# Latent attention: both sums of a pair in one PSUM bank, the turned outputs copied ahead of the cast; linear attention: bias rows loaded with the weights, another order of sums

## The chip, the cores and the metric

One Trainium2 chip, a program on 8 cores. The batch has four members; cores 2b and 2b + 1 both compute member b in full, with no exchange between cores. The metric is device microseconds of the slowest core, the median of several executions.

## The reference, cut to what matters

`x` is (4, 128, 128): 128 latent tokens of width 128 for each member. Six stages follow one another, each added to `x` behind a layer norm. The change touches the first two.

Latent cross attention: 2048 context tokens and the 128 latents themselves are the keys (17 tiles of 128), 16 heads of 64, with normalised queries and keys:

```
kv_in = concat([layernorm(ctx), latents], 1);  q = latents @ Wq;  k, v = split(kv_in @ Wkv)
q, k  = rmsnorm(q, qn_g), rmsnorm(k, kn_g)
out   = softmax(q @ k.T * 64**-0.5, masked) @ v;   x = x + out @ Wout + bout
```

Linear attention, then its feed-forward, in one residual:

```
q, k, v = src @ Wq + bq, src @ Wk + bk, src @ Wv + bv;  q, k = elu(q) + 1, elu(k) + 1
o  = (q @ (k.T @ v)) / (q @ sum(k) + 1e-6)            # for each of 16 heads
x1 = layernorm(src + o @ Wo + bo);  out = layernorm(x1 + gelu(x1 @ W1 + b1) @ W2 + b2)
```

The local transformer (6 layers) and three late stages come after and aren't touched.

## The kernel before, in words

Each stage is one function with a block in which every engine has its own hand-written list of instructions; the engines meet only through semaphores, and an instruction list is executed in order. At the end of a stage all engines meet before the next begins.

**Latent attention (`latent_cross_attention`).** First the context tiles are projected, normalised and turned (up to 91 us). Then the loop runs over 8 pairs of heads (`p`) and 5 units each (`c`; four units of 4 key tiles, the last of 1 tile), 40 units `u`. For unit `u`:

- TensorE, `score`: mask and shift product (L572) and scores (L576) into bank pair 0/1 or 2/3, in turn. A "rough score" in bf16 for the next pair (L552, banks 4 and 5) stands in units 0 (chunks 0 and 1), 1 (chunk 2) and 2 (chunks 3 and 4); VectorE takes its maxima (L864), and each rough score waits for the maxima of the one before.
- ScalarE, `exponent` (L736) into `prob`, then `keep_prob` (L743), the cast to f16, the high half of the probabilities.
- VectorE, `keep_low` (L878), and GpSimd (L499): the low halves of the even and the odd head.
- TensorE, `gather` (L602), two units behind the score: for each key tile and each head three f16 matmuls, which add probabilities times tokens. The even head's sum (129 columns, the last of them the sum of probabilities) lies in bank 6 and the odd one's in bank 7, for every pair. So the first gather of pair `p` waits until both sums of pair `p - 1` were read out: VectorE takes the reciprocals (L883) and the odd sum times its reciprocal (L887) in unit 1, ScalarE the even one (L747), behind the cast of unit 1.
- `turn_gathered` (L612) turns both in unit 3, ScalarE copies them as `o_T` (`keep_out_turned`, L751) in unit 3 behind the cast, `value` (L619) multiplies by the value weights in unit 4, VectorE copies that in unit 0 or later (L891).
- In unit 4 ScalarE also copies the next pair's shift (`keep_shift`, L727, twice), for which the next pair's first mask product waits.

TensorE's order in a unit is: score, first rough score, turning, value, gather of two units ago, second rough score. The last pair (p = 7) has no rough scores.

SP's list in this stage: context, weights, mask, then, behind the penalty rows, ten small mask-row transfers and the weights of the linear stage (`LinearWeights.load`, L141 to L147, issued from 53 to 65 us). SP issues nothing more until the next stage.

**Linear attention (`linear_attention`).** SP begins with the bias rows of key and value, each spread over 128 partitions (L1034, L1035), then the constants and two layers of weights of the transformer. TensorE: warming matmuls (L1054), the turned source (L1058), key projection in halves (L1080), query half 0 (L1067), value half 0 (L1062), query half 1, the sum k.T @ v of pairs 0 to 2 (`sum_up(0)`, L1075), value half 1, `sum_up(1)` and `sum_up(2)`, four warming matmuls (in fp32, so eight records), numerators (L1100), turning (L1108), output (L1113), feed-forward. VectorE adds the key row (L1176), the value row (`keep_value`, L1179), the query features (`query_feature`, L1186), keeps half of each sum (`keep_sums`, L1190; ScalarE keeps the other half at L1155, behind the exponents of the query, L1151), then for each group of pairs the denominators and the output (L1210 to L1212).

Of the kernel before, what the change touches and what calls it, by code (L numbers as in the profile page):

```python
# [22 lines left out]
F32 = mybir.dt.float32  # L23
BF16 = mybir.dt.bfloat16
F16 = mybir.dt.float16
U8 = mybir.dt.uint8
# [7 lines left out]
B = 1  # L34
# [92 lines left out]
class LinearWeights:  # L127
# [145 lines left out]
def latent_cross_attention(nc, io, g):  # L273
# [27 lines left out]
    with ExitStack() as ctx:  # L301
# [17 lines left out]
        maskb = s.sb("maskb", [P, CTX], U8)  # L319
# [11 lines left out]
        gain_rows = s.sb("gain_rows", [P, 2, DH])  # L331
# [7 lines left out]
        kn = p_T[:].rearrange("p r a e n -> p (r a e n)").bitcast(F32)[:, 0:2 * INNER].rearrange("p (a n) -> p a n", a=2)  # L339
# [4 lines left out]
        mask_rows = s.sb("mask_rows", [P, NG, P])  # L344
        mask_T = s.sb("mask_T", [P, NG, P], BF16)
# [3 lines left out]
        x_halves = s.sb("x_halves", [P, KT, 2, D + 2], F16)  # L349

# [3 lines left out]
        bound, over = s.sb("bound", [P, 2, D + 1]), s.sb("over", [P, D])  # L354
# [3 lines left out]
        own_rows = s.sb("own_rows", [P, 2, D])  # L358
        lat_n = s.sb("lat_n", [P, B, D])
# [22 lines left out]
        summed, rsum_ready, o_even, o_odd, o_turned, oT_ready, v_ready, att_ready = (s.sem(n) for n in  # L382
            ("summed", "rsum_ready", "o_even", "o_odd", "o_turned", "oT_ready", "v_ready", "att_ready"))
# [14 lines left out]
        def half(e):  # L398
            return slice(e * DH, (e + 1) * DH)

# [13 lines left out]
        def _(sp):  # L414
# [5 lines left out]
            sp.dma_start(maskb[:], mask(slice(0, 1))).then_inc(mask_in, 16)  # L420
# [16 lines left out]
        def _(pool):  # L437
# [31 lines left out]
            nc.gpsimd.memset(mask_rows[:], 1.0).then_inc(shift_set, 1)  # L469
            for b in range(B):  # L470
                for t in range(NT + 1):
# [11 lines left out]
                    if t == TABLE_AT:  # L483
                        pool.wait_ge(mask_in_rows, 16 * 10)
                        nc.gpsimd.tensor_copy(mask_T[:], mask_rows[:]).then_inc(mask_set, 1)
# [5 lines left out]
                nc.gpsimd.tensor_tensor(xn[:, CT, :], lat[:, 0, :], over[:], ALU.mult).then_inc(xn_ready, 1)  # L491
# [11 lines left out]
        def _(pe):  # L503
# [84 lines left out]
            def gather(u):  # L588
# [1751 lines left out]
```

## Time and profile before

| what | value |
|---|---|
| runs before (us) | 518.93, 502.41, 503.61; median 503.61 |
| profiled execution | 502.95 us; span of its slowest core, core 3: 501.1 us |
| spans of cores 0 to 7 (us) | 500.7, 496.1, 497.3, 501.1, 496.0, 495.5, 499.4, 496.8 |
| granted clock, cores 0 to 7 | 0.971, 0.981, 0.971, 0.964, 0.977, 0.983, 0.974, 0.977 |
| busy on core 3 | TensorE 436.6 us (87%), VectorE 307.7 (61%), ScalarE 280.2 (56%), GpSimd 178.1 (36%) |
| latent loop on core 3 | first score 91.2 us; first mask product of two pairs in a row: 138.01 and 153.64, so 15.63 a pair; last gather over at 217.1 |
| linear stage on core 3 | first instruction 221.7, last 254.0 |
| key projection's start, and the two bias additions | core 3: 224.54, 226.70 and 228.33; core 0: 223.93, 227.53 and 228.14 |

Times are microseconds from the span's start unless marked ns. A line of the timeline is: start, duration, engine, line, operation, output<-input, shapes, count, and in brackets how long the engine had been idle and what ended that. PE is TensorE's matmuls, PEld its weight loads (which run beside them), DVE VectorE, ACT ScalarE, POOL GpSimd, SPq the queue that issues transfers. A matmul in fp32 leaves two records. The durations of merged matmuls overlap, so their step is shorter than the duration of one. The granted clock is TensorE's, as a share of 2.4 GHz.

### The profile page before, as it was taken

To read this page: it belongs to the slowest core of one execution; us is meant where nothing else is said; L and a number is where in the kernel's file an instruction comes from. 1 tells how busy PE (TensorE), PEld (TensorE's weight loads), DVE (VectorE), ACT (ScalarE), POOL (GpSimd) and SP (SyncE) were. 2 spreads that over 40 slices of the span, in tenths; PEclk is the share of its full clock that TensorE was granted. 3 is DMA by queue.
4 is the path that set the end of the run, shared out by engine and by line. 5 is a ranking of instruction groups with operands and counts; after the bars stand their busy time and mean duration, and the time that the engine had idled before them with its cause. 6 is when DMAs were issued, how large, how long until landed. Compare 5 with 4: busy or idle time off the path is not lost. (4 is left out here: it accounts for less than half of the span.)

```text
span 501.1 us, 9417 instructions; the slowest of 8 cores (495.5 to 501.1 us)
## 1 busy us (share of the span) xinstructions
PE 436.6 (87%) x3570; PEld 327.0 (65%) x3570; DVE 307.7 (61%) x798; ACT 280.2 (56%) x487; POOL 178.1 (36%) x264
## 2 busy tenths in 40 slices
PE   6779997899999999978868988989989899896984
PEld 5535554677776777764744957849669487594764
DVE  2979887666776567233547558385593764932465
ACT  1346776667767677726326466475563755633512
POOL 1667674633433334320055043070440703500000
PEclk9899998799999999987999999999999999996999
DMA  4700570000000000018800046570340600000000
GB/s 121 178 2 1 155 88 0 2 3 1 2 3 3 1 1 1 3 51 233 273 1 0 1 136 150 139 225 2 95 133 0 216 12 0 3 1 1 1 0 6
DMA packets 25929, 28.13 MB, mean 56 GB/s; under 512 B 3834, under 2 KB 22556, under 8 KB 25116
## 3 DMA queue, kind: packets, MB, share of 16 engines
q1 hardware_dynamic: 25868, 27.53, 20.3%
q8 instruction: 28, 0.46, 0.4%
q14 instruction: 17, 0.14, 0.1%
q10 hardware_dynamic: 16, 0.00, 0.0%
HBM read 27.44 MB, written 0.07 MB: 55 GB/s over the span
## 5 line engine op out<-in xcount | busy, mean ns | idle before, releaser
L499 POOL TENSOR_TENSOR xa_p_T<-xa_prob,xa_p_T 128x512 f16<-128x512 f32 (+1 forms) x40 | 50.5, 1270 | 71.4 <-ACT xa_p_T L743 71.4
L736 ACT ACTIVATE xa_prob<-xa_bank,xa_gain 128x1024 f32<-128x1024 f32 (+1 forms) x40 | 42.9, 1073 | 31.8 <-PE xa_bank L576 24.3
L864 DVE CUSTOM_DVE_ANT_0 xa_w_q<-xa_bank,xa_pen 128x512 bf16<-128x512 f32 (+1 forms) x80 | 45.3, 606 | 22.7 <-PE xa_bank L552 22.7
L602 PE MATMUL xa_bank<-xa_x_halves,xa_p_T 128*128 128x129 f16 (+1 forms) x816 | 53.6, 221 | 3.2 <-ACT xa_o L747 3.2
L602 PEld LDWEIGHTS xa_bank<-xa_x_halves,xa_p_T 128*128 128x128 f16 x816 | 48.0, 98 | 11.4 <-issue 9.9
L878 DVE TENSOR_TENSOR xa_p_T<-xa_prob,xa_p_T 128x512 f16<-128x512 f32 (+1 forms) x40 | 32.1, 804 | 26.6 <-ACT xa_p_T L743 26.6
L576 PE MATMUL xa_bank<-xa_queries,xa_keys 64*128 64x128 f32 x544 | 43.0, 296 | 0.0
L576 PEld LDWEIGHTS xa_bank<-xa_queries,xa_keys 64*128 64x128 f32 x544 | 35.1, 195 | 8.0 <-issue 7.5
L521 PE MATMUL xa_bank<-xa_w_kv,xa_xn_T 128*128 128x512 f32 x68 | 33.7, 618 | 5.8 <-DVE xa_p_T L840 3.5
L743 ACT CAST xa_p_T<-xa_prob 128x1024 f16<-128x1024 f32 (+1 forms) x40 | 36.7, 917 | 1.3
L124 POOL TENSOR_TENSOR lt_ln_rstd<-lt_ln_var,g_mhalf 128x1 f32<-128x1 f32 x7 | 3.8, 548 | 86.6 <-DVE lt_ln_var L114 86.6
L704 ACT ACTIVATE xa_prob<-xa_bank 128x1024 f32<-128x1024 f32 x18 | 18.5, 1026 | 20.9 <-PE xa_bank L521 20.9
L1347 POOL TENSOR_TENSOR lt_t<-lt_raw,lt_rot 128x512 f32<-128x512 f32 x12 | 15.2, 1271 | 31.8 <-ACT lt_raw L1559 31.8
L1440 PE MATMUL lt_bank<-lt_v,lt_p_T 128*128 128x65 f32 x192 | 24.3, 275 | 1.4 <-ACT lt_p_T L1579 1.4
L533 PEld LDWEIGHTS xa_bank<-g_ident,xa_p_T 128*128 128x128 f32 x144 | 17.7, 148 | 11.9 <-issue 10.8
L1440 PEld LDWEIGHTS lt_bank<-lt_v,lt_p_T 128*128 128x128 f32 x192 | 22.9, 191 | 2.9 <-ACT lt_p_T L1579 2.8
L521 PEld LDWEIGHTS xa_bank<-xa_w_kv,xa_xn_T 128*128 128x128 f32 x68 | 11.5, 189 | 19.8 <-issue 8.1
L1378 PE MATMUL lt_bank<-g_lt_w_qkv,lt_xs_T 128*128 128x512 f32 x48 | 22.1, 600 | 1.6 <-ACT lt_sq L1555 1.0
L840 DVE TENSOR_TENSOR xa_p_T<-xa_bank,xa_rn 128x1024 f32<-128x1024 f32 x18 | 22.0, 1223 | 2.2 <-POOL xa_rn L479 0.4
L1543 ACT ACT_TABLE_LOAD x18 | 23.1, 1283 | 0.3
L1654 DVE TENSOR_REDUCE lt_bank<-lt_sq 128x8 f32<-128x512 f32 x24 | 15.4, 687 | 12.3 <-ACT lt_sq L1555 12.3
L533 PE MATMUL xa_bank<-g_ident,xa_p_T 128*128 128x128 f32 x144 | 20.1, 286 | 3.1 <-ACT xa_keys L719 3.1
(442 smaller groups left out, 1015.0 us busy)
## 6 DMA issues: line engine op xcount, KB each, us to landing
g_lt_w_qkv<-in_L_ffn_Wqkv_dram SPq DMA_DIRECT2D x6, 1536.0 KB
g_lt_w_o<-in_L_ffn_Wo_dram SPq DMA_DIRECT2D x6, 512.0 KB
g_lt_w<-in_L_ffn_W_dram SPq DMA_DIRECT2D x6, 341.0 KB
g_ctx_raw<-in_ctx_dram SPq DMA_DIRECT2D x4, 256.0 KB, 6.0
xa_w_kv<-in_L_xattn_Wkv_dram SPq DMA_DIRECT2D x2, 512.0 KB, 11.7
g_me_e<-in_L_ffn_ew_dram SPq DMA_DIRECT2D x2, 512.0 KB, 5.5
g_lt_gains<-in_L_ffn_gains_dram SPq DMA_DIRECT2D x6, 128.0 KB
g_lt_w<-in_L_ffn_W_dram SPq DMA_DIRECT2D x6, 128.0 KB
```

What stands on the lines that cost most here:

```text
L499: nc.gpsimd.tensor_tensor(p_T[:, u % RING, 1, 1, 0:n], prob[:, u % RING, 1, 0:n], p_T[:, u % RING, 0, 1, 0:n], ALU.subtract).then_inc(low_ ...
L521: mm = nc.tensor.matmul(bank[:, 2 * (t % LAG) + c, :], keys, w, start=True, stop=True)
L533: mm = nc.tensor.transpose(bank[:, 6 + half, c * P:(c + 1) * P], kn[:, t % 2, k * P:(k + 1) * P], ident[:])
L576: mm = nc.tensor.matmul(bank[:, sim_banks(u)[e], j * P:(j + 1) * P], keys[half(e), t, p, :], queries[half(e), p, :], start=False, stop=(j ...
L602: mm = nc.tensor.matmul(bank[:, 6 + e, 0:n], p_T[:, u % RING, p_half, e, j * P:(j + 1) * P], x_halves[:, t, x_half, 0:n], start=(t == 0 an ...
L736: nc.scalar.activation(prob[:, u % RING, :, 0:n], bank[:, first:first + 2, 0:n], ACT.Exp, bias=exp_bias, scale=unit).then_inc(exp_ready, 1)
L743: nc.scalar.copy(p_T[:, u % RING, 0, :, 0:n], prob[:, u % RING, :, 0:n]).then_inc(p_high, 1)
L864: nc.vector.tensor_tensor_reduce(out=unused[:, e, 0:n], in0=bank[:, rough_banks(p, c)[e], 0:n], in1=pen[:, lo:lo + n], scale=1.0, scalar=- ...
L878: nc.vector.tensor_tensor(p_T[:, u % RING, 1, 0, 0:n], prob[:, u % RING, 0, 0:n], p_T[:, u % RING, 0, 0, 0:n], ALU.subtract).then_inc(low_ ...
L1378: nc.tensor.matmul(bank[:, m, :], xs_T[:], w_qkv[:, u, first:first + WG], start=True, stop=True).then_inc(proj_ready, 1)
L1440: mm = nc.tensor.matmul(bank[:, OUT_BANK[grp][e], i * (DH + 1):(i + 1) * (DH + 1)], p_T[:, j, i, :], v[:, h, :], start=True, stop=True)
L1543: nc.scalar.activation(warm[:], ident[:, 0:1], function)
```

## The change

Latent attention. (1) The sums of a pair lie in one bank, even head in columns 0 to 128, odd head in columns 256 to 384; pair `p` uses bank 6 + p % 2. Only the first matmul of the pair in that bank opens the accumulation. The first gather of pair `p` waits for the read-out of pair `p - 2`. (2) One VectorE multiply reads out both sums (`o_ready` in place of `o_even` and `o_odd`); ScalarE's `keep_gathered` is gone. (3) ScalarE's copy of the turned outputs stands between exponent and cast of unit 3 instead of behind the cast. (4) Seven small tiles become parts of others whose contents aren't in use at that time (`maskb`, `mask_rows`, `mask_T`, `gain_rows`, `over`, `own_rows`, `lat_n`).

Linear attention. (5) The two bias rows are loaded by `LinearWeights.load`, at the end of its list, and counted in its total; the stage's own two transfers and the waits for them are gone. (6) TensorE does value half 1 ahead of `sum_up(0)`, and the four warming matmuls behind the sums are gone. (7) VectorE does the second query feature behind the first kept sum instead of behind the third.

```diff
@@ class LinearWeights @@
+        self.row_k, self.row_v = s.sb("la_row_k", [P, INNER]), s.sb("la_row_v", [P, INNER])
-        self.total = 16 * (6 + 2 + len(self.ROWS))
+        self.total = 16 * (6 + 2 + 2 + len(self.ROWS))
...
+        for w, n in ((self.row_k, "bk"), (self.row_v, "bv")):
+            sp.dma_start(w[:], row(io["L0_attn_" + n])).then_inc(self.loaded, 16)
@@ latent_cross_attention, storage @@
-        maskb = s.sb("maskb", [P, CTX], U8)
-        gain_rows = s.sb("gain_rows", [P, 2, DH])
+        flat_p, flat_prob = p_T[:].rearrange("p r a e n -> p (r a e n)").bitcast(F32), prob[:].rearrange("p r e n -> p (r e n)")
+        lat_n = flat_p[:, 2 * INNER:2 * INNER + B * D].rearrange("p (b d) -> p b d", d=D)
+        own_rows = flat_prob[:, 2 * INNER:2 * INNER + 2 * D].rearrange("p (a d) -> p a d", d=D)
-        mask_rows = s.sb("mask_rows", [P, NG, P])
-        mask_T = s.sb("mask_T", [P, NG, P], BF16)
+        mask_T = w_q[:].bitcast(BF16)[:, 2 * BANK:2 * BANK + NG * P].rearrange("p (c k) -> p c k", k=P)
+        mask_rows = flat_x[:, 0:2 * NG * P].bitcast(F32).rearrange("p (c k) -> p c k", k=P)
...
@@ latent_cross_attention @@
+        def sums_of(p):
+            return bank[:, 6 + p % 2, :].rearrange("p (e n) -> p e n", e=2)
...
@@ TensorE: gather @@
-                if c == 0 and p > 0:
-                    pe.wait_ge(o_even, p)
-                    pe.wait_ge(o_odd, p)
+                if c == 0 and p > 1:
+                    pe.wait_ge(o_ready, p - 1)
...
-                            mm = nc.tensor.matmul(bank[:, 6 + e, 0:n], p_T[:, u % RING, p_half, e, j * P:(j + 1) * P], x_halves[:, t, x_half, 0:n],
-                                                  start=(t == 0 and i == 0), stop=(t == KT - 1 and i == 2))
+                            mm = nc.tensor.matmul(sums_of(p)[:, e, 0:n], p_T[:, u % RING, p_half, e, j * P:(j + 1) * P], x_halves[:, t, x_half, 0:n],
+                                                  start=(t == 0 and i == 0 and e == 0), stop=(t == KT - 1 and i == 2 and e == 1))
@@ TensorE: turn_gathered @@
-                pe.wait_ge(o_even, p + 1)
-                pe.wait_ge(o_odd, p + 1)
+                pe.wait_ge(o_ready, p + 1)
@@ ScalarE @@
-            def keep_gathered(p):
-                act.wait_ge(rsum_ready, p + 1)
-                nc.scalar.activation(o[:, 0, :], bank[:, 6, 0:D], ACT.Copy, scale=rsum[:, 0:1]).then_inc(o_even, 1)
...
                     exponent(u)
-                    keep_prob(u)
-                    if c == BEHIND - 1 and p > 0:
-                        keep_gathered(p - 1)
                     if c == OUT_AT and p > 0:
                         keep_out_turned(p - 1)
+                    keep_prob(u)
                     if c == TOP_AT and p + 1 < PAIRS:
                         keep_shift(p + 1)
-                keep_gathered(PAIRS - 1)
@@ VectorE: normalise_gathered @@
-                nc.vector.reciprocal(rsum[:], bank[:, 6:8, D]).then_inc(rsum_ready, 1)
+                nc.vector.reciprocal(rsum[:], sums_of(p)[:, :, D]).then_inc(rsum_ready, 1)
...
-                nc.vector.tensor_scalar(o[:, 1, :], bank[:, 7, 0:D], rsum[:, 1:2], None, ALU.mult).then_inc(o_odd, 1)
+                nc.vector.tensor_tensor(o[:], sums_of(p)[:, :, 0:D], rsum[:].unsqueeze(2).to_broadcast([P, 2, D]), ALU.mult).then_inc(o_ready, 1)
@@ linear_attention @@
-    WARM = (5, 4, 9, 8)
+    WARM = (5, 9, 8)
-        row_k, row_v = s.sb("row_k", [P, INNER]), s.sb("row_v", [P, INNER])
+        row_k, row_v = w.row_k, w.row_v
...
-            sp.dma_start(row_k[:], row(io["L0_attn_bk"])).then_inc(row_k_in, 16)
-            sp.dma_start(row_v[:], row(io["L0_attn_bv"])).then_inc(row_v_in, 16)
@@ TensorE @@
             project_query(1)
+            pe.wait_ge(qexp_ready, 1)
+            project_value(1)
             pe.wait_ge(ones_ready, 1)
             sum_up(0)
-            pe.wait_ge(qexp_ready, 1)
-            project_value(1)
             sum_up(1)
             sum_up(2)
-            stay_warm(WARM[1])
@@ VectorE @@
-            dve.wait_ge(row_k_in, 16)
...
-            dve.wait_ge(row_v_in, 16)
...
             keep_sums(0)
+            query_feature(1)
             keep_sums(1)
             keep_sums(2)
-            query_feature(1)
```

## Rows read from the trace of the kernel before

**Rows 1.** The cores: the slowest one, span and granted clock.
```profile
core 3: 501.1 us, clock 0.964
```

**Rows 2.** TensorE's waits on core 3: total, times, longest.
```profile
PE xa_bank L602 <- ACT xa_o L747: 3.2, 7, 1.0
PE xa_bank L619 <- ACT xa_o_T L751: 1.5, 7, 0.4
```

**Rows 3.** Windows of core 3: length, engines' busy us (instructions), granted clock, DMA share, GB/s.
```profile
core 3: us, PE busy (x) PEld busy (x) DVE busy (x) ACT busy (x) POOL busy (x), PEclk, DMA share, GB/s
141.57:147.21 5.64, 5.27 (x70) 3.88 (x68) 5.59 (x16) 4.41 (x6) 2.83 (x2) 1.00 0.01 3
148.96:153.59 4.63, 4.45 (x61) 3.60 (x61) 2.02 (x4) 4.54 (x7) 2.10 (x2) 1.00 0.01 4
...
229.00:233.00 4.00, 3.79 (x10) 2.21 (x10) 1.31 (x4) 3.07 (x10) 0.00 (x0) 0.50 1.01 309
```

**Rows 4.** Timeline of core 3, units 1 and 2 of a pair.
```profile
144.22 1.04 ACT L743 CAST xa_p_T<-xa_prob 128x1024 f16<-128x1024 f32 x1
...
144.94 0.35 DVE L887 TENSOR_SCALAR xa_o<-xa_bank,xa_rsum 128x128 f32<-128x128 f32 x1
...
145.30 0.69 DVE L878 TENSOR_TENSOR xa_p_T<-xa_prob,xa_p_T 128x512 f16<-128x512 f32 x1
...
145.79 1.53 PE L602 MATMUL xa_bank<-xa_x_halves,xa_p_T 128*128 128x129 f16 x24 [0.37 <-ACT xa_o L747]
...
147.13 0.08 DVE L864 DVE_READ_ACCUMULATOR2_ANT xa_mx<- 128x1 f32 x1
147.27 0.10 PEld L552 LDWEIGHTS xa_bank<-xa_keys,xa_queries 64*128 64x128 bf16 x2
```

**Rows 5.** Line 1710 in the transformer stage: duration in ns, min/median/max.
```profile
L1710 DVE TENSOR_TENSOR lt_out<-lt_bank,lt_rsum x24: 424/424/426, 278.6 to 442.5; 128x256 f32<-128x256 f32 x24
```

**Rows 6.** Timeline of core 3, ScalarE in units 3 and 4.
```profile
148.96 1.21 ACT L736 ACTIVATE xa_prob<-xa_bank,xa_gain 128x1024 f32<-128x1024 f32 x1 [1.25 <-POOL xa_p_T L499]
...
150.20 1.04 ACT L743 CAST xa_p_T<-xa_prob 128x1024 f16<-128x1024 f32 x1
...
151.15 0.47 ACT L751 ACTIVATE xa_o_T<-xa_bank,xa_bound 128x256 f32<-128x256 f32 x1
...
152.42 1.17 ACT L727 CAST xa_shift_T<-xa_bank 1x512 bf16<-1x512 f32 x2
...
153.64 0.09 PEld L572 LDWEIGHTS xa_bank<-xa_shift_T,xa_mask_T 5*128 5x128 bf16 x2 [0.23 <-ACT xa_shift_T L727]
```

**Rows 7.** Timeline of core 3, the last pair.
```profile
207.32 1.67 POOL L499 TENSOR_TENSOR xa_p_T<-xa_prob,xa_p_T 128x512 f16<-128x512 f32 x1 [1.23 <-ACT xa_p_T L743]
...
207.80 1.53 PE L602 MATMUL xa_bank<-xa_x_halves,xa_p_T 128*128 128x129 f16 x24 [1.02 <-ACT xa_o L747]
...
213.87 3.25 PE L602 MATMUL xa_bank<-xa_x_halves,xa_p_T 128*128 128x129 f16 x54
```

**Rows 8.** Timeline of core 3, the middle of the linear stage.
```profile
236.47 0.69 DVE L1179 TENSOR_TENSOR la_v_one<-la_bank,la_row_v 128x512 f32<-128x512 f32 x1 [1.79 <-PE la_bank L1062]
236.95 0.68 ACT L1151 ACTIVATE la_q_exp<-la_q_neg 128x512 f32<-128x512 f32 x1
...
238.19 0.73 DVE L1190 COPY la_kv<-la_bank 64x195 f32<-64x195 f32 x2 [0.77 <-PE la_bank L1075]
...
238.44 1.05 PE L1054 MATMUL la_bank<-g_ident 128*128 128x128 f32 x8
...
238.85 0.67 DVE L1186 TENSOR_TENSOR la_q_phi<-la_q_pos,la_q_exp 128x512 f32<-128x512 f32 x1
...
239.33 1.96 PE L1100 MATMUL la_bank<-la_kv,la_q_phi 128*128 128x130 f32 x16
240.20 0.17 DVE L1210 TENSOR_SCALAR la_den<-la_bank 128x6 f32<-128x6 f32 x1 [0.68 <-PE la_bank L1100]
```

**Rows 9.** Timeline of core 0, the addition of the key's bias row.
```profile
227.53 1.29 DVE L1176 TENSOR_TENSOR la_k_lin<-la_bank,la_row_k 128x512 f32<-128x512 f32 x2 [4.02 <-DMA la_row_k<-in_L_attn_bk_dram]
```

**Rows 10.** The page's costliest groups: busy us, mean ns of one, idle before.
```profile
L602 PE MATMUL xa_bank<-xa_x_halves,xa_p_T 128*128 128x129 f16 (+1 forms) x816 | 53.6, 221 | 3.2 <-ACT xa_o L747 3.2
```

More of the change, by code:

```diff
@@ L381, in latent_cross_attention @@
             ("sim_ready", "exp_ready", "p_high", "low_even", "low_odd"))
[L382 to L383 removed]
+        summed, rsum_ready, o_ready, o_turned, oT_ready, v_ready, att_ready = (s.sem(n) for n in
+            ("summed", "rsum_ready", "o_ready", "o_turned", "oT_ready", "v_ready", "att_ready"))
         latn_ready, latT_turned, latT_ready = s.sem("latn_ready"), s.sem("latT_turned"), s.sem("latT_ready")
@@ L419, in _ @@
             sp.dma_start(w_kv[:, 0:INNER], io["L0_xattn_Wkv"][:, 0:INNER]).then_inc(w_k_in, 16)
-            sp.dma_start(maskb[:], mask(slice(0, 1))).then_inc(mask_in, 16)
+            sp.dma_start(maskb, mask(slice(0, 1))).then_inc(mask_in, 16)
             sp.dma_start(w_kv[:, INNER:], io["L0_xattn_Wkv"][:, INNER:]).then_inc(w_in, 16)
@@ L490, in _ @@
                         affine_tokens(t - 2)
-                nc.gpsimd.tensor_tensor(xn[:, CT, :], lat[:, 0, :], over[:], ALU.mult).then_inc(xn_ready, 1)
+                nc.gpsimd.tensor_tensor(xn[:, CT, :], lat[:, 0, :], over, ALU.mult).then_inc(xn_ready, 1)
                 pool.wait_ge(xn_ready, CT + 1)
@@ L756, in _ @@
             nc.scalar.copy(rows[:, 0:4, :].rearrange("p a d -> p (a d)"), bank[:, 0, :]).then_inc(affine_in, 1)
-            nc.scalar.copy(gain_rows[:], bank[:, 1, 0:2 * P].rearrange("p (a d) -> p a d", a=2)[:, :, 0:DH]).then_inc(affine_in, 1)
+            nc.scalar.copy(gain_rows, bank[:, 1, 0:2 * P].rearrange("p (a d) -> p a d", a=2)[:, :, 0:DH]).then_inc(affine_in, 1)
             act.wait_ge(affine_in, AFFINE_KEPT)
@@ L895, in affine @@
                 dve.wait_ge(affine_in, AFFINE_KEPT)
-                own.link(nc.vector.tensor_tensor(lat[:], lat_n[:], rows[:, 2:3, :].to_broadcast([P, B, D]), ALU.mult))
+                own.link(nc.vector.tensor_tensor(lat[:], lat_n, rows[:, 2:3, :].to_broadcast([P, B, D]), ALU.mult))
                 nc.vector.tensor_tensor(lat[:], lat[:], rows[:, 3:4, :].to_broadcast([P, B, D]), ALU.add)
@@ L901, in bound_tokens @@
                 dve.wait_ge(bound_ready, 1)
-                own.link(nc.vector.reciprocal(over[:], bound[:, 1, 0:D]))
-                nc.vector.tensor_tensor(own_rows[:], rows[:, 0:2, :], over[:].unsqueeze(1).to_broadcast([P, 2, D]), ALU.mult).then_inc(over_ready, 1)
+                own.link(nc.vector.reciprocal(over, bound[:, 1, 0:D]))
+                nc.vector.tensor_tensor(own_rows, rows[:, 0:2, :], over.unsqueeze(1).to_broadcast([P, 2, D]), ALU.mult).then_inc(over_ready, 1)
             def mask_penalty(c):
                 tiles = slice(4 * c, 4 * c + 4)
-                nc.vector.tensor_scalar(pen[:, c * BANK:(c + 1) * BANK].rearrange("a (t p) -> a t p", p=P), maskb[:].rearrange("a (p t) -> a t p", p=P)[:, tiles, :],
+                nc.vector.tensor_scalar(pen[:, c * BANK:(c + 1) * BANK].rearrange("a (t p) -> a t p", p=P), maskb.rearrange("a (p t) -> a t p", p=P)[:, tiles, :],
                                         1.0, BIG, ALU.subtract, ALU.mult).then_inc(pen_ready, 1)
```

20 lines of the change are left out of this document (11 added, 9 removed).

## The prediction

> **What bounds the kernel now.** I read the cores first: core 3 ends last, 501.1 us at a mean granted clock of 0.964 [rows 1]. Its profiled execution took 502.95 us, so 1.85 us lie around the span; the median of the runs shown is 503.61, 0.66 more. The latent loop runs from 91 to 217 us of core 3: eight pairs of five units, 15.63 us a pair from pair 1 on (table above). The linear stage runs from 221.7 to 254. The change touches these two and only moves storage elsewhere.
>
> The waits of TensorE come next: the gather waited 3.2 us in 7 times for the even sum on ScalarE, the value product 1.5 us in 7 times for the turned outputs [rows 2]. That is what the edits aim at. But a wait that ends is worth only what is not late next, so I read one pair (start 138.0 us) by its windows and its timeline. Two other engines have no room in it. From 141.57 to 147.21 VectorE is busy 5.59 of 5.64 us; from 148.96 to 153.59 ScalarE is busy 4.54 of 4.63 us [rows 3]. The pair is therefore a ring: the score of unit 0, VectorE's maxima and low halves up to the release of the last rough score, the score of unit 3, ScalarE's chain up to the shift copy, the next score of unit 0.
>
> **The gather's wait (one bank for both sums, one multiply).** TensorE starts the gather of unit 0 at 145.79 after 0.37 us of waiting. With two banks in turn that wait goes, and the gather starts at 145.42. Right behind it in TensorE's queue stands rough score 4, which needs the bank that VectorE is still reading: the read of the accumulator ends at 147.13 + 0.08 = 147.21 and the weights of L552 load at 147.27 [rows 4]. So the 0.37 us becomes waiting at L552, in six pairs. Price of the gain there: 0.
>
> VectorE itself gets more to do: a 128x256 multiply for a 128x128 one. The same form elsewhere, PSUM by a broadcast column, takes 424 ns [rows 5] against 350 ns [rows 4], +0.074 us. Is this on the ring? The next instruction, the low half of unit 1, needs ScalarE's cast, which ends at 144.22 + 1.04 = 145.26; it starts at 145.30, when the old multiply (144.94 + 0.35 = 145.29) is over as well [rows 4]. Independent VectorE instructions start about 0.08 before the one ahead has ended (the maxima do: 0.69 long, 0.61 apart), so the new one frees the engine at 145.28. I take 0; the bounds are 0 and 6 x 0.074 = +0.44 us. Below 0 it can't be, as the cast stays where it is.
>
> The Trainium skill, "VectorE: DVE Perf Modes", section on the TRN2 errata, gives a PSUM source 120 cycles plus one per element at 0.96 GHz, 258 and 392 ns. By it the multiply would grow by 133 ns and the six pairs by up to 0.8 us; the rows give 350 and 424, and the measured rows decide.
>
> The even sum leaves ScalarE (0.36 us a pair). The exponent of unit 2 starts some 0.15 us earlier; it isn't on the ring, so 0.
>
> **The turned outputs ahead of the cast.** ScalarE's order in units 3 and 4 is exponent, cast, turned outputs, exponent, cast, two shift copies, and the next pair's mask product loads its weights at 153.64, right after these end at 152.42 + 1.17 = 153.59 [rows 6]. The work stays the same, but the seams differ. A cast behind its own exponent starts 0.03 us after its end (148.96 + 1.21 = 150.17, then 150.20); the copy behind the cast starts 0.09 before the end (151.15 against 151.24) [rows 6]. With the copy between exponent and cast both seams overlap, and the exponent of unit 4 still overlaps: 0.12 us less a pair. The turned outputs wait for two transposes, which stand right behind score 3, whose end releases the exponent at 148.96; that exponent covers them. TensorE gets its value product at once and saves the 0.2 us there (1.5 in 7), so ScalarE alone decides. The cast of unit 3 ends 0.2 to 0.4 us later, at 151.5, and GpSimd's low half at most 1.67 after that [rows 7], 153.2; the gather that reads it stands behind the whole next score, which begins after 153.4. Worth 0.12 x 6 = -0.7 us; bounds 0 (if ScalarE's seam costs 0.03 in any order) and -0.2 x 6 = -1.2.
>
> **The last pair** has no rough scores, hence no VectorE limit. There the gather waited 1.02 us before 207.80 [rows 7]. Without it the gather and all behind it on TensorE come some 1.15 us earlier (1.02, and the overlap of one record with the next). ScalarE doesn't follow wholly: exponent and cast of unit 2 start 0.16 earlier (without the even sum) and end at 209.5, the exponent of unit 3 at 210.8, the copy at 211.2, the cast at 212.1. The value product then finds its copy ready, and gather 2 runs from about 212.4 to 213.7; but GpSimd's low half behind the cast takes 1.67 [rows 7], so gather 3 can't start before 213.85. Before, gathers 2 to 4 ran through from 213.87 [rows 7], 54 records in 3.25, of 0.057 us a step, gather 3 from 213.87 + 24 x 0.057 = 215.2. Worth -1.3 us; bounds -1.0 (the first wait alone) and -1.5. The tail: one multiply of 424 ns in place of two side by side of 0.35 and 0.37, +0.06, beside TensorE's output product, so 0 to +0.06.
>
> **Linear stage, order.** Before, VectorE takes the second value half at 236.47, TensorE ends eight warming matmuls at 239.3, numerators from 239.33, first denominators at 240.20 [rows 8]. After: the value product changes places with sum 0. Sixteen records of L1100 span 1.96 us and eight of L1054 1.05, so a step is 0.91 / 8 = 0.114 and six are 0.68: the second half comes at 235.79, all sums 0.68 earlier, at 237.9. ScalarE's exponent of the second query half isn't moved (236.95 + 0.68 = 237.63), its first kept sum follows at 237.97. VectorE then does the query feature (0.67) and two kept sums (0.73) from 237.67 [rows 8]: free at 239.0. The numerators start at 238.0 with no warming ahead, 0.9 before that. First denominators at 239.0: -1.2 us; bounds -0.9 (the warming alone) and -1.3 (TensorE alone). Behind it nothing changes.
>
> **Linear stage, bias rows.** On core 3 the key projection ended just as the row was there; nothing gained. On core 0 the first addition waited for the row's transfer until 227.53 [rows 9]; core 3 needs 2.16 and 3.79 us from the projection's start to the two additions (table above). Core 0 would have them at 223.93 + 2.16 = 226.09 and + 3.79 = 227.72 instead of 227.53 and 228.14 (0.61 apart), so TensorE's next step, which waits for the second, 0.4 us earlier. The bound is 0 to -0.4 for cores 0 and 3; I take 0. The two loads, 512 KB each, go to the end of SP's list near 65 us; nothing on SP is behind them until 221 us, and the linear stage's wait for all its weights stands 155 us later. The transformer weights are issued 0.9 us earlier. That the mask rows, the affine rows and the latents lie in other tiles' storage adds no wait and no instruction: 0.
>
> **Sum**: 0 (gather) - 0.7 - 1.3 + 0.05 - 1.2 + 0 = -3.15 us. 502.95 - 3.15 = 499.8; from the median, 500.5. I say 500.2. By the bounds the sum runs from +0.44 + 0 - 1.0 + 0.06 - 0.9 = -1.4 to -1.2 - 1.5 - 1.3 - 0.4 = -4.4, that is 501.5 to 498.5 from the profiled execution.
>
> **Rivals.** (a) All of TensorE's waits come back: VectorE has some room I don't see. 3.2 + 1.5 [rows 2] + 1.2 + 0.4 = -6.3, 496.7 us. For it: the waits are real and VectorE's seam at L552 is only 0.06. Against: 5.59 of 5.64 busy [rows 3].
> (b) It doesn't do what it says: the multiply lands on the ring (+0.44), the seams give nothing, and one of the slower cores decides by other things. Only the last pair's wait is left, about -0.6: 502.4.
> (c) The clock. Core 3 had a granted clock of 0.50, the 1.2 GHz level, from 229 to 233 [rows 3], after TensorE had been idle for most of the gap between the stages. The eight warming matmuls now fall away. If the clock falls at 238, each record takes twice its step: 16 numerators (+1.8), and with about 60 more records up to the stage's end at most +7, some of it hidden: I take +5 - 3.15, 504.8. Against: the gap they leave is only 237.9 to 238.0.
> The Trainium skill, "TensorE: Matmul & The Clock Gate", section "Why this matters for your kernels", warns that gaps without matmuls put the engine back to half rate, which speaks for keeping such matmuls; by it this case would be dear only where a gap opens.
> (d) Slower: accumulating alternately into two halves of one bank stalls TensorE at each change of half. 136 tiles x 2 changes = 272 places; the most a change can cost is a record's length less its step, 221 - 57 = 164 ns, 45 us [rows 7, 10]. It decides from (10 + 3.15) / 272 = 48 ns a change on; at that, 513 us. For it: no row of this kernel accumulates so. Against: three accumulations in a row into one bank already go at 57 ns.
>
> **How the numbers follow.** Forecast 0.62; (a) 0.13; (b) 0.14; (c) 0.07; (d) 0.02; the rest 0.02, a run whose slowest core has a better clock. This kernel's measurement tells about 2% (10 us) from no change. Faster by over 2%: 0.01 of (a) and the rest, say 0.02. Slower: (d) and a little of (c), 0.03. Within 2%: 0.95. The range takes (a), (b) and half of (c), and the 0.6 us by which the median may stand off: 496.5 to 503.8.
>
> **What would show it.** The gather of unit 0 no longer waits but L552 does, about 0.4 us in each of pairs 1 to 6; a pair takes 15.5 us, not 15.63 or 15.2; the last pair ends 1.3 us sooner after its first score; gathers still go at 57 ns a record; the first denominators follow the key projection's start 1.2 us sooner; the granted clock stays 1.00 from 238 on. It is wrong if the pair's period moves by over 0.2 us, or if the linear stage keeps its 32 us with an equal clock.

## The result, and the profile after

The changed kernel's profiled execution took 498.13 us, against 502.95 before. Over the timed runs the ratio to the kernel before, measured on the same chip, is 0.9896, with a 95% interval of 0.9861 to 0.9931: 5.2 us less (3.5 to 7.0), by the rule of 2% no difference. (Some runs of both kernels took 515 us or more, with a lower granted clock on the cores of one die; the ratio leaves them out.) The forecast was 500.2 us, a fall of 3.15; the fall is 2 us larger, and where those 2 us are is the main question of this part.

```profile
core 0: 495.9 us, clock 0.970
...
core 4: 496.4 us, clock 0.970
core 5: 491.5 us, clock 0.980
```
These are the slowest core (4) of the changed kernel and two others. The spans of the eight have a mean of 494.06 us, where before has 497.86. A mean of the cores, stage by stage, is worth more here than the whole time: each stage has a few discrete lengths by its clock, and the loop starts between 88.5 and 94.0 us by chance on all kernels of this case.

**The loop.** TensorE's waits on core 4 (total, times, longest), against [rows 2]:
```profile
PE xa_bank L562 <- DVE xa_mx L865: 2.2, 6, 0.4
...
PE xa_bank L582 <- ACT xa_shift_T L735: 1.2, 7, 0.3
```
The 3.2 us at the gather are gone, and 2.2 us in six times have appeared at the rough score (L562; L552 before). The value product waits no more. The wait for the shift copy, of which the same view of before lists one of 0.3 us, now stands in all seven pairs that have one, 1.2 us. The same pair as in [rows 4] and [rows 6], started here at 138.94:
```profile
145.68 0.16 DVE L884 RECIPROCAL xa_rsum<-xa_bank 128x2 f32<-128x2 f32 x1
...
145.87 0.42 DVE L888 TENSOR_TENSOR xa_o<-xa_bank,xa_rsum 128x256 f32<-128x256 f32 x1
...
146.23 0.69 DVE L879 TENSOR_TENSOR xa_p_T<-xa_prob,xa_p_T 128x512 f16<-128x512 f32 x1
...
146.29 1.54 PE L611 MATMUL xa_bank<-xa_x_halves,xa_p_T 128*128 128x129 f16 x24
...
148.20 0.10 PEld L562 LDWEIGHTS xa_bank<-xa_keys,xa_queries 64*128 64x128 bf16 x2 [0.54 <-DVE xa_mx L865]
...
149.89 1.20 ACT L744 ACTIVATE xa_prob<-xa_bank,xa_gain 128x1024 f32<-128x1024 f32 x1 [1.43 <-PE xa_bank L586]
...
151.00 0.46 ACT L755 ACTIVATE xa_o_T<-xa_bank,xa_bound 128x256 f32<-128x256 f32 x1
151.35 1.04 ACT L751 CAST xa_p_T<-xa_prob 128x1024 f16<-128x1024 f32 x1
...
152.29 0.57 ACT L744 ACTIVATE xa_prob<-xa_bank,xa_gain 128x256 f32<-128x256 f32 x1
...
152.35 0.44 PE L627 MATMUL xa_bank<-xa_o_T,xa_w_kv 128*64 128x128 f32 x4
...
152.89 0.41 ACT L751 CAST xa_p_T<-xa_prob 128x256 f16<-128x256 f32 x1
153.20 1.17 ACT L735 CAST xa_shift_T<-xa_bank 1x512 bf16<-1x512 f32 x2
...
154.43 0.09 PEld L582 LDWEIGHTS xa_bank<-xa_shift_T,xa_w_q 5*128 5x128 bf16 x2 [0.34 <-ACT xa_shift_T L735]
```
Read it from the pair's start. The gather begins 7.35 us behind it, 7.78 before: 0.43 won. The rough score loads its weights at 9.26 us, and at 147.27 - 138.01 = 9.26 before: all 0.43 given back 2 us later. The exponent of unit 3 is at 10.95 in both. Only then comes a gain: with the copy between exponent and cast, ScalarE's seams are -0.09, -0.11, -0.10, +0.03 and -0.10 us, and it ends at 15.43 instead of 15.58. A pair takes 15.49 us for 15.63 (15.485 by the mean of six).

The last pair (compare [rows 7]):
```profile
212.64 2.10 POOL L509 TENSOR_TENSOR xa_p_T<-xa_prob,xa_p_T 128x512 f16<-128x512 f32 x2 [1.12 <-ACT xa_p_T L751]
...
214.44 1.87 PE L611 MATMUL xa_bank<-xa_x_halves,xa_p_T 128*128 128x129 f16 x30 [0.27 <-DVE xa_p_T L879]
...
216.35 0.17 DVE L884 RECIPROCAL xa_rsum<-xa_bank 128x2 f32<-128x2 f32 x1 [1.70 <-PE xa_bank L611]
```
From the pair's first score to the reciprocal: 15.47 us (200.88 to 216.35), 16.62 before, 1.15 less. The gathers keep their pace, as the page's row shows against [rows 10]:
```profile
L611 PE MATMUL xa_bank<-xa_x_halves,xa_p_T 128*128 128x129 f16 (+1 forms) x816 | 53.9, 221 | 0.3 <-DVE xa_p_T L879 0.3
```

**The linear stage**, on core 5 (clock 1.00 throughout this stretch), against [rows 8]:
```profile
229.03 0.69 DVE L1176 TENSOR_TENSOR la_v_one<-la_bank,g_la_row_v 128x512 f32<-128x512 f32 x1 [0.68 <-PE la_bank L1061]
...
230.97 0.69 DVE L1183 TENSOR_TENSOR la_q_phi<-la_q_pos,la_q_exp 128x512 f32<-128x512 f32 x1 [0.91 <-ACT la_q_exp L1149]
...
231.31 2.05 PE L1098 MATMUL la_bank<-la_kv,la_q_phi 128*128 128x130 f32 x16
231.57 0.55 DVE L1187 COPY la_kv<-la_bank 64x195 f32<-64x195 f32 x2
...
232.25 0.17 DVE L1206 TENSOR_SCALAR la_den<-la_bank 128x6 f32<-128x6 f32 x1
```
The query feature now begins ahead of the numerators (231.31), the second and third kept sum run beside them, and no warming products stand before them. From the stage's first product to the first denominators: 15.5 us here, 16.7 on the cores of before with the same clock and no wait for a row.

**The rest of the program**, whose code is the same: from the transformer's first product to the end it takes 246.0 to 246.2 us on seven cores before and 244.5 to 244.7 on seven after. No step of the prediction has this.

### The profile page after: what moved, and what is told of

It reads as the page before. It is cut to its first block and busy times, and to the rows that moved or that the text cites. A ratio compares the mean times of both kernels' runs of the same rounds, so it can differ in the third digit from the quotient of the medians.

```text
span 496.4 us, 9383 instructions; the slowest of 8 cores (491.5 to 496.4 us)
## 1 busy us (share of the span) xinstructions
PE 433.4 (87%) x3562; PEld 326.0 (66%) x3562; DVE 309.3 (62%) x798; ACT 277.6 (56%) x479; POOL 178.7 (36%) x264
## 5 line engine op out<-in xcount | busy, mean ns | idle before, releaser
L879 DVE TENSOR_TENSOR xa_p_T<-xa_prob,xa_p_T 128x512 f16<-128x512 f32 (+1 forms) x40 | 33.5, 840 | 25.1 <-ACT xa_p_T L751 25.1
L531 PE MATMUL xa_bank<-xa_w_kv,xa_xn_T 128*128 128x512 f32 x68 | 35.0, 639 | 7.5 <-DVE xa_p_T L841 5.2
## 6 DMA issues: line engine op xcount, KB each, us to landing
g_ctx_raw<-in_ctx_dram SPq DMA_DIRECT2D x4, 256.0 KB, 6.7
```

Of the source, the lines that this page charges most:

```text
L531: mm = nc.tensor.matmul(bank[:, 2 * (t % LAG) + c, :], keys, w, start=True, stop=True)
L879: nc.vector.tensor_tensor(p_T[:, u % RING, 1, 0, 0:n], prob[:, u % RING, 0, 0:n], p_T[:, u % RING, 0, 0, 0:n], ALU.subtract).then_inc(low_ ...
```

## The experiments

All kernels in one table, by which the sections below are read. "Loop" is first to last masked product, on the cores whose clock is full there (others are up to 2.0 us longer); "stage" is the linear stage, first product to last addition, mean of eight cores; "1st add." the first key bias addition behind the stage's first product, mean, with the number of cores on which it waited for its row's transfer; "end" the transformer's first product to the program's end, median of the cores; ratio to before, with its interval.
```
kernel         pair   loop   stage  1st add.  end    ratio
before         15.63  119.4  31.2   5.35 (4)  246.1  1
after          15.49  117.4  29.3   4.72 (0)  244.6  0.990 (0.986 to 0.993)
after_again    15.49  117.5  29.7   4.97 (0)  244.6  0.987 (0.985 to 0.989)
latent_only    15.49  117.5  31.2   5.21 (4)  246.1  0.995 (0.992 to 0.997)
linear_only           119.4  29.2   4.58 (0)  244.6  0.993 (0.991 to 0.996)
order_only            119.4  30.8   5.56 (5)  244.9  0.994 (0.992 to 0.995)
warm_kept             117.5  29.7   4.71 (0)  244.6  0.990 (0.986 to 0.993)
no_warm               119.4  31.0   5.43 (5)  246.3  1.001 (0.997 to 1.004)
rows_only             119.4  30.3   4.52 (0)  245.9  0.997 (0.995 to 1.000)
sums_only      15.63  118.3  31.8   5.12 (3)  246.3  1.000 (0.997 to 1.003)
late_by_four          117.5  32.0*  -         246.3  0.991 (0.988 to 0.994)
low_later      15.05  114.8  29.1   -         244.6  0.980 (0.974 to 0.985)
shift_sooner   15.25  115.7  29.3   -         244.6  0.985 (0.980 to 0.989)
both_later     14.81  113.1  30.0   -         244.6  0.977 (0.974 to 0.981)
* about 1.3 of it the delay written in
```

**The changed kernel again.**

> The changed kernel once more. Its profiled execution showed three separate gains: the attention loop 2.0 us shorter (first to last mask product, 119.4 to 117.4 us on cores with equal clocks), the linear stage 1.2 to 1.8 us shorter, and 1.5 us at the very end of the program, in lines that the change doesn't touch, where the granted clock differed between the cores. Theory A: the first two belong to the change and the third, with the 0.9 us by which the loop started later, is chance of the clock. Then the loop and linear figures come back within 0.2 us and the 1.5 us is there on some cores and not on others, as in before; the ratio is 0.990 to 0.995. Theory B: the end of the program gains through the change as well. Then 244.6 us from the transformer's first product to the end on at least seven cores again, and a ratio of 0.985 to 0.991.

Theory A falls, B holds: all eight cores take 244.5 to 244.7 us to the end, and the ratio, 0.9871, is in B's range. Of the loop's later start (91.4 us in both runs, 90.5 before) A was right: kernels with the old storage started at 91.1 (sums_only) to 92.3 (latent_only), so before was the early one. Without the time up to the loop the mean core fell by 4.7 and 4.9 us in the two.

**The loop's edits alone.** The diff is that of the change with storage, rows and linear order left as before.

> The kernel before with the attention loop's edits alone (sums of a pair in one bank each, one multiply for both heads, turned outputs copied ahead of the cast); storage, bias rows and linear order as before. My theory: all of the loop's gain is here, so first to last mask product 117.4 us where the kernel before has 119.4 (at equal clocks), pairs of 15.49 us, linear stage 30.2 us as before, whole time 1.9 to 2.2 us less (ratio 0.9955 to 0.9965). Rival, storage matters too: the loop starts at 90.5 us on average here as in before, against 91.4 in the changed kernel, which would make it 0.9 us better than the sum. Rival, the loop's gain comes from the freed storage: the loop stays at 119.4.

The loop is 117.5 us and nothing else moved: first theory. (The ratio, 0.9945, is under the 0.9955 to 0.9965 expected, which its interval holds.) The rivals with the storage are out: the loop started at 92.3 us without it.

**The linear edits and the storage alone.**

> The changed kernel with the attention loop's edits undone: bias rows with the weights, the new order in the linear stage and the new storage stay. My theory: loop at 119.4 us, linear stage 29.0 us from the first warming product to its last instruction (30.2 before), whole time 1.2 us less than before, ratio 0.9975; 0.4 us more on a core where the bias addition had waited for its row. If the storage delays the loop's start, its mean over the cores is 91.4 us again and the gain is 0.3 us only. If the loop's gain came from the storage, the loop is at 117.4 here.

Loop 119.4, stage 29.0 on the typical core, as expected; but the ratio is 0.9933 and not 0.9975, and the end of the program is at 244.6 us. So what shortens the end sits in this half of the change.

**The linear order alone.**
```diff
             project_query(1)
+            pe.wait_ge(qexp_ready, 1)
+            project_value(1)
...
             sum_up(0)
-            pe.wait_ge(qexp_ready, 1)
-            project_value(1)
             sum_up(1)
             sum_up(2)
-            stay_warm(WARM[1])
```
(and on VectorE the query feature 1 ahead of kept sums 1 and 2)

> The kernel before with the linear stage's order alone: value projection 1 ahead of the sums, query feature 1 ahead of the second and third copy of the sums, and the warming products after the sums gone. Bias rows are loaded in the stage as before. My theory: the 1.2 us are all here, bias addition to first denominators 10.8 us (11.9 before), ratio 0.9975, with the wait for the bias row still there on one or more cores. Rival, the clock: with the warming products gone it falls before the first group of pairs, the stage loses more than it gains, 1 us or more above before. Rival, the bias rows' early load carries it: the stage stays at 30.2 us.

The stage fell by 0.4 us in the mean only, as five cores waited for the row. On core 5, which didn't, the first denominators come at 15.5 us, 1.2 sooner. The clock rival failed: the clock fell nowhere between the sums and the numerators. (On cores 2, 6 and 7 it fell 24 to 25 us ahead of the transformer's first product, behind long waits for the row, and was back 17 to 21 us ahead of it; the numerators begin about 16 ahead.) The end fell to 244.9: the order alone brings most of that gain. The wait on core 6, a timeline row:
```profile
227.57 1.29 DVE L1175 TENSOR_TENSOR la_k_lin<-la_bank,la_row_k 128x512 f32<-128x512 f32 x2 [4.59 <-DMA la_row_k<-in_L_attn_bk_dram]
```
This addition stands 6.97 us behind the stage's first product, 2.2 more than the 4.8 of an undisturbed core.

**Warming products kept, or taken away alone.**
In warm_kept the changed kernel gets the line back, in no_warm the kernel before loses it:
```diff
             sum_up(2)
+            stay_warm(WARM[1])
```

> The changed kernel with the four warming products kept where they stood, behind the third sum. The time from the transformer's first product to the end is 244.5 to 244.7 us on 22 of the 24 cores of the three kernels so far that have both the bias rows with the weights and the new order, 244.8 to 245.4 us with the new order alone, and 246.0 to 246.2 us on 15 of the 16 cores of the two kernels without either edit; the code of that part is the same in all. Theory A, the warming products do it: here it is 246.1 us again and the whole time 1.5 us more than the changed kernel's (ratio about 0.991). Theory B, the order of the stage or the rows do it: 244.6 us. Within the linear stage both expect 0.0 to 0.3 us more from key bias addition to first denominators, as the four products end before the first group's sums are copied.

> The kernel before without the four warming products of the linear stage, nothing else. Theory A (they decide the end of the program): 244.6 to 245.0 us from the transformer's first product to the end, and the linear stage as before (first denominators 16.7 us after the stage's first product on an undisturbed core), ratio 0.997. Theory B: 246.1 us and a ratio of 1.000. Rival of the prediction's (c), the clock falls for want of the products: denominators 1 us or more later and the granted clock at half rate between 234 and 240 us.

Theory A falls twice: 244.6 us with the products, 246.3 without. They cost 0.5 us up to the first denominators in the changed kernel (9.8 for 9.3 us from the second addition on, where up to 0.3 was expected). Their absence alone brings the kernel before's first denominators 0.8 us sooner (9.8 for 10.5), where none was expected; 0.5 of it is left at the transformer's first product (31.0 us behind the stage's first on core 6, 31.4 before), and the ratio shows nothing of it. Neither of the two alone decides the end.

**Bias rows and storage alone.**

> The kernel before with the new storage and the bias rows loaded with the weights, nothing else. The stage's first bias addition waited for its row on 4 cores of the kernel before, up to 1.5 us beyond the 4.8 us at which the undisturbed cores begin it, on 5 cores with the new order alone and 4 with the loop's edits alone, and on none of 24 with the rows early. Theory: here no core waits for a row, the first addition stands 4.6 to 5.4 us behind the stage's first product, and the mean of the stage over the cores falls by 0.6 to 0.8 us (31.2 to 30.5); loop 119.4 us, end of the program 246.1 us (or 244.6, if it is the rows that decide it); ratio 0.998. Rival, the rows only delay the weights: stage unchanged, 1.000.

No core waits for a row. Over five kernels with the rows in the stage the first addition stands at 5.33 us in the mean, over five with early rows (before late_by_four) at 4.70: 0.6 us. TensorE's next step waits for the second addition, and there it is 6.48 and 6.11 us, 0.4. Seven of the 40 cores with the rows in the stage also had a fall of the clock 7 to 10 us behind the stage's first product, and none of the 40 with early rows. The stage fell by 0.9, more than expected, since four cores ran more of its projections at the full clock (first additions at 3.75 to 4.43 us); how much of that is chance I can't tell.

**One bank for both sums, one multiply, alone.**

> The kernel before with the even and odd sums of a pair in one bank, pairs alternating between two banks, and one multiply on VectorE for both heads; the turned outputs stay behind the cast. Theory (the prediction's): the wait of 0.4 us per pair in front of the gather only moves to the rough score behind it, so pairs keep 15.63 us and only the last pair and the tail gain, 1.2 us: first to last mask product 118.5 to 119.4 us. Rival, all waits come back: pairs of 15.2 us, the loop 3 us shorter. Rival, alternating two sums in one bank stalls: gathers of 24 records over 1.5 us. The gain of 0.14 us a pair that the changed kernel shows is then all by the moved copy.

The pair keeps 15.63 us to the hundredth and the loop is 118.3, so only the last pair gained. TensorE's waits on core 5 (total, times, longest; one of the seven, 0.9 us long, stands in pair 0, on some cores of every kernel):
```profile
PE xa_bank L556 <- DVE xa_mx L859: 3.1, 7, 0.9
...
PE xa_bank L621 <- ACT xa_o_T L749: 1.5, 7, 0.4
```
The 0.14 us a pair of the whole change is therefore all the moved copy's: six times 0.145 is the 0.9 us between 118.3 and 117.4. The ratio of 1.000 shows how a real 1.1 us vanishes in whole times.

**Why the end of the program is shorter.** I looked for the moments at which the granted clock fell and rose, counted from the transformer's first product. Three windows of the same place in the program, before on core 7 (it begins 250.7 us into the span) and after on core 5 (247.0); columns as in [rows 3]:
```profile
450.00:452.00 2.00, 0.86 (x4) 0.82 (x4) 0.63 (x3) 0.00 (x0) 0.08 (x1) 0.57 0.01 4
452.00:458.00 6.00, 4.72 (x13) 2.81 (x12) 0.64 (x2) 3.07 (x7) 0.47 (x1) 0.50 0.00 0
458.00:460.00 2.00, 2.00 (x4) 0.83 (x3) 0.69 (x1) 0.00 (x0) 0.00 (x0) 0.50 0.00 0
```
```profile
446.30:448.30 2.00, 0.88 (x4) 0.52 (x4) 0.63 (x3) 0.00 (x0) 0.12 (x1) 0.86 0.02 8
448.30:454.30 6.00, 4.74 (x12) 3.01 (x13) 0.64 (x2) 3.07 (x7) 0.43 (x1) 0.50 0.00 0
454.30:456.30 2.00, 2.00 (x5) 0.88 (x5) 1.44 (x3) 0.00 (x0) 0.00 (x0) 0.93 0.00 0
```
The clock falls in the first window in both, where TensorE is busy for less than half the time, at the transformer's end: early in it before (mean 0.57), late in it after (0.86). In the third, TensorE is busy all 2.00 us in both, but before it still runs at 0.50, the 1.2 GHz level, and after mostly at the 2.4 GHz level. What it costs shows in the eight long products that follow, the same on both:
```profile
456.27 5.79 PE L1826 MATMUL last_bank<-g_ctx_k_T,ta_qc_T 128*128 128x512 f32 x8 [0.46 <-DVE ta_vc L1911]
```
```profile
452.22 4.85 PE L1822 MATMUL last_bank<-g_ctx_k_T,ta_qc_T 128*128 128x512 f32 x8 [0.46 <-DVE ta_vc L1907]
```
Each such fall and rise, placed from windows of 1 us, fits one pattern:
```
kernels                                cores  falls at        back at         end, us
before, latent_only, rows_only,
  no_warm, sums_only                   30     199.4 to 200.2  209.7 to 210.5  245.8 to 246.4
the same five, other cores              6     200.3 to 201.6  207.2 to 208.4  244.7 to 245.2
order_only, after, after_again,
  linear_only, warm_kept               36     200.3 to 201.6  207.1 to 208.4  244.4 to 245.4
four of the ten, with another
  fall at 0.7 to 1.4 us                 8     202.1 to 202.8  208.9 to 209.6  246.1 to 246.5
```
These are all 80 cores of ten kernels. The second line matters most: six cores of kernels without the new order fell late and have the short end as well. So it isn't the kernel but the place of the fall that decides, and a fall just behind the transformer's start goes with an end as late as the long stretch's.

Counted from the linear stage's first product instead, the fall doesn't move. I take cores on which the clock fell 2.2 to 2.4 us behind that product and not again in the stage: cores 1 and 7 of before, 6 of no_warm, 3 and 6 of warm_kept, 5, 6 and 7 of after. On all eight the clock falls 230.9 to 231.0 us behind that product, while the transformer's first product comes 31.4, 31.0, 30.7 and 30.2 us behind it in the four kernels. The clock is back at 241.2 to 241.3 us in the first two and at 237.8 to 237.9 in the other two. The window of the fall on core 6 of no_warm (the stage's first product is at 220.78) and on core 6 of warm_kept (217.50):
```profile
451.00:453.00 2.00, 0.84 (x4) 0.82 (x4) 0.63 (x3) 0.00 (x0) 0.06 (x1) 0.70 0.02 4
```
```profile
448.00:450.00 2.00, 1.19 (x4) 0.82 (x4) 0.63 (x3) 0.12 (x1) 0.55 (x1) 0.63 0.02 8
```
A mean of 0.70 is 1.2 us of the window at half rate, so the fall is at 451.8, and 0.63 is 1.5 us, so it is at 448.5. The order moves the program forward under falls that stay, by 0.5 us in no_warm (two of eight ends short), 0.7 in warm_kept and 1.2 in after (ends short but for cores with the early fall). To set that place by hand I delayed the changed kernel:
```diff
+            for _ in range(4):
+                own.link(nc.vector.tensor_tensor(x_res[:, 0, :], res[:], x1[:, 0, :], ALU.add))
             nc.vector.tensor_tensor(x_res[:, 0, :], res[:], x1[:, 0, :], ALU.add)
```

> The changed kernel with the last addition of the linear stage written four times more ahead of itself, each waiting for the one before: 1.3 us of pure delay by 0.29 us and its own wait each, and no other difference. In the ten profiles so far the granted clock falls once between 199 and 203 us behind the transformer's first product; where it falls at 200.2 us or before, it is back 10.3 us later and the program ends 246 us behind that product, where it falls at 200.3 us or after, it is back 6.8 us later and the end comes at 244.7 us. Theory A: the time at which the clock falls is tied to what the linear stage did 220 us before, and the order edit moves the program 1.2 us forward against it, from 199.7 to 200.9. Then the delay of 1.3 us puts the fall back to 199.5 to 199.9 on most cores, the end to 246.1 us, and 1.3 us of delay cost 2.8 us in the whole time. Theory B: the gain of 1.4 us at the end has another cause (code, layout, chance). Then 244.6 us stay and the delay costs 1.3 us.

No core kept 244.6 us. Three went back to falls at 199.8 to 200.0 and to 246.1 us, as theory A has it. The other five did what it hadn't foreseen: on four the clock also fell once at 1.4 us behind the transformer's first product (back at 8.2) and then at 202.8, with 246.4 us; core 0 fell at 203.0 and took 245.7. The windows of core 5:
```profile
450.20:452.20 2.00, 0.52 (x2) 0.55 (x3) 0.62 (x3) 0.00 (x0) 0.00 (x0) 0.63 0.01 4
452.20:458.20 6.00, 4.72 (x15) 3.07 (x14) 0.79 (x3) 3.07 (x7) 0.55 (x1) 0.50 0.00 1
458.20:460.20 2.00, 2.00 (x3) 0.67 (x2) 0.69 (x1) 0.00 (x0) 0.00 (x0) 0.50 0.00 0
```
The mean span of this execution is 3.3 to 3.5 us above those of the changed kernel's two, but 0.6 us of that lies ahead of the delay. From the first denominators to the end, where the delay is, the mean core takes 262.2 us against 259.3 and 259.5: 2.7 to 2.9 us for 1.3 us of work (2.8 expected). By the ratios (0.991 against 0.990 and 0.987) it is 0.8 to 2.0 us, with wide intervals. So a shift of the program against the clock's changes moves 1.4 to 1.5 us at its end. Why one core's changes stand 231.0 us behind the stage's first product, and why the delay brought the early fall on four cores, isn't shown.

**Beyond both kernels.** What the pair still waits for are L562 and L582. Both moves are within one engine's order:
```diff
-                        for k in maxima_at(p).get(c, ()):
+                        for n, k in enumerate(maxima_at(p).get(c, ())):
                             mask_part(p + 1, k)
+                            if c == 2 and p > 0 and n == 0:
+                                keep_low(u - 1)
...
-                    keep_low(u)
+                    if c != 1 or p == 0 or p + 1 == PAIRS:
+                        keep_low(u)
```
for low_later (VectorE), and for shift_sooner (ScalarE) keep_prob(u) moved:
```diff
-                    keep_prob(u)
                     if c == TOP_AT and p + 1 < PAIRS:
                         keep_shift(p + 1)
+                    keep_prob(u)
```

> The changed kernel with VectorE's lower part of unit 1 moved behind the first masked part of unit 2 in pairs 1 to 6, so that the reciprocal and the multiply of the sums, the row maximum and what the rough score of unit 3 waits for come 0.7 us earlier. In the changed kernel TensorE waits 0.37 to 0.4 us a pair for that maximum. Theory: the wait goes and the loop falls by 0.4 us in each of six pairs, 117.4 to 115.1 us. Rival: the gather of unit 1 then waits for its lower part, and nothing is won: 117.4 us or more.

15.05 us a pair, 0.44 less, loop 114.8 (115.1 expected). The order on VectorE, core 5 (pair started at 134.60 us):
```profile
141.53 0.42 DVE L888 TENSOR_TENSOR xa_o<-xa_bank,xa_rsum 128x256 f32<-128x256 f32 x1
...
142.05 0.69 DVE L865 CUSTOM_DVE_ANT_0 xa_w_q<-xa_bank,xa_pen 128x512 bf16<-128x512 f32 x1
...
143.42 0.23 PE L562 MATMUL xa_bank<-xa_keys,xa_queries 64*128 64x128 bf16 x2
```
The maximum follows the multiply at once, and L562 starts with no wait at 8.82 us from the pair's start (9.26 in the changed kernel).

> The changed kernel with ScalarE's copy of the next pair's shifts ahead of the cast of the pair's last unit. In the changed kernel TensorE waits 0.3 us for that copy at the head of each of the next seven pairs. Theory: the cast takes about 1 us, so the wait goes, six or seven times 0.3 us: 117.4 to 115.4 us. Rival: the copy itself waits for the shifts to be turned on TensorE, so ScalarE stands still ahead of the cast and the time is the same or worse by the length of that standstill, 117.4 to 119 us.

15.25 us a pair, 0.24 less where 0.3 was expected; loop 115.7 (115.4 expected).

> The two moves together. Theory: the two waits stand at different places of the pair and both go, the loop takes 113.2 us and a pair 14.8 us against 15.49, the whole time falls 4 us below the changed kernel's (ratio to the kernel before about 0.981). Rival: ScalarE and VectorE are then at their bound, and of the second wait less than half comes back: 114.5 us or more.

14.81 us a pair and 113.1 us for the loop, 0.1 below the expectation: 0.68 a pair, the sum of 0.44 and 0.24. The whole time is 0.977 of the kernel before (about 0.981 expected, the end of the interval). TensorE's waits on core 6, with only pair 0's left of the two:
```profile
PE xa_bank L562 <- DVE xa_mx L865: 0.9, 1, 0.9
PE xa_bank L582 <- DVE xa_shift_T L940: 0.8, 1, 0.8
```

## Why the prediction was right, and where it wasn't

The time lies in the range and the change is within 2%, but the sum was 2 us short: one term was too small and one was missing.

- **The gather, "Price of the gain there: 0."** Right. The wait went to the rough score, 0.37 us in six pairs (2.2 in all), and sums_only kept 15.63.
- **The wider multiply, 0.** Right: 0.42 us as read from [rows 5], and the low half behind it starts at 7.29 us of the pair, as before (145.30 - 138.01). By the table row that the prediction took from the Trainium skill, "VectorE: DVE Perf Modes", section on the TRN2 errata, it would be 392 ns, an estimate: not what this chip took. The same section has (N + 151) / 0.96 ns for an fp32 `tensor_tensor` add of N elements; carried over to this multiply that is an estimate of 424 ns, and [rows 5] agree.
- **The turned outputs, -0.7.** Measured 6 x 0.14 = -0.9; the seams were read rightly.
- **The last pair, -1.3.** Measured -1.15. Gather 3 was to begin 213.85 - 200.54 = 13.3 us behind the pair's first score and began at 214.44 - 200.88 = 13.56, after a wait of 0.27 us.
- **The linear order, -1.2.** Measured -1.2 on cores of equal clock.
- **"Bias rows: I take 0".** This step failed. It was worked out on cores 0 and 3, the slowest of one execution; but four of eight cores waited for the row, and over ten kernels the first addition came 0.6 us sooner with early rows, up to 2.2 on a single core. At the second addition, by which the prediction rightly counted, it is 0.4 us in the mean, part of it perhaps chance of the clock. The bound of 0.4 holds for core 0, for which it was worked out (6.97 us, against 6.6 on cores with the same clock), and not for single cores of other executions: 7.54 us on core 6 of order_only.
- **"Behind it nothing changes."** This step failed too, and it is the larger: -1.4 us at the end of the program, in code that neither the diff nor the sum touches, where the stretch at half rate is now 6.8 us long and not 10.2. The profile of before held the hint: its core 5 took 244.7 us for what the seven others did in 246.1.

With these the sum is -0.9 - 1.2 - 1.2 - 0.4 - 1.4 = -5.1 us, beside 5.2 from the ratio and 4.7 to 4.9 from the cores' means.

Rival (a), all waits back, -6.3 us, comes close in the whole time, and its mechanism is refuted: L562 waits. Whoever judged by the time alone would have picked between two wrong sums. Rival (b) is out by the stages, (d) by 24 gather records in 1.54 us, against 1.53 [rows 4] with a bank each. Rival (c) is out where it was placed, at 238 us: the clock was 1.00. The Trainium skill, "TensorE: Matmul & The Clock Gate", section "Why this matters for your kernels", has gaps without matmuls lower the clock. The trace agrees at the transformer's end in that TensorE is idle for 1.99 us on end where the clock falls (core 7 of before, up to 451.14; granted 0.57 in the window above), and that is where the clock did move the time, with the sign that I hadn't given it. On the changed kernel's core 0 the clock also fell 1.2 us behind the transformer's first product, which cost it 1.6 us.

## What to carry to other kernels

A wait removed in front of an engine's queue is worth what is late next in that queue: look 2 us on, at the next wait for the busiest engine, and then reorder the engines that it waits for, which here brought 4.3 us more, twice what the change brought in the loop. Compare a change by stages and on all cores, with clocks at hand: terms of 1 us show to a tenth there and not at all in whole times, and an input's late transfer is to be judged on the core it hits worst. Where a half-rate stretch lies in a late stage, any change of 1 us ahead of it may move its edge, for 1.5 us of gain or loss; leave room for that in the range.

## What the hardware showed that I had not expected

- The granted clock's fall at the transformer's end came at 199.4 to 200.2 or at 200.3 to 201.6 us behind the same matmul, on cores where that matmul stood anywhere from 246.7 to 256.0 us into the span, so they don't go by the span's time. Nor do they move with that matmul when the linear stage changes: on cores with the same clock in that stage they stand 231.0 us behind its first product in four kernels, while the transformer's first product moves by 1.2 us. In the one case TensorE stayed at half rate for 10.2 us, in the other for 6.8.
- An extra 1.3 us of VectorE work at the end of the linear stage made the rest of the program, that work included, 2.7 to 2.9 us longer.
